# The first layer's selective scan and its experts in one block, the expert products cut into pieces

**Profiler page.** How to read it: one execution, slowest core, us unless ns; L and a number is a source line. 1 busy time by engine, 2 the same in 40 slices (tenths; PEclk the granted TensorE clock), 3 DMA queues, 4 the chain that set the end, 5 groups by cost and what they waited for, 6 DMA issues and landing times. The chain is left out here.

```text
span 1051.3 us, 13014 instructions; the slowest of 8 cores (1036.3 to 1051.3 us)
## 1 busy us (share of the span) xinstructions
PE 825.1 (78%) x4169; PEld 609.1 (58%) x4169; DVE 649.4 (62%) x1415; ACT 470.1 (45%) x960; POOL 317.7 (30%) x362
## 2 busy tenths in 40 slices
PE   2366794476788979889798897998576996689996
PEld 1121353254677557775577765797455885467775
DVE  3999445768784586855877658754424666246731
ACT  4344112474545655556555556533322333225542
POOL 1599000049985045750356603500010000000000
PEclk9599897678999999999999999999896998679998
DMA  5000003100300003000020020000098200200000
GB/s 150 0 1 1 0 1 86 41 1 21 101 22 1 21 1 101 21 1 21 1 93 30 1 74 14 2 1 2 10 373 222 80 1 0 91 1 1 1 2 10
DMA packets 17299, 42.03 MB, mean 40 GB/s; under 512 B 7376, under 2 KB 8688, under 8 KB 15184
## 3 DMA queue, kind: packets, MB, share of 16 engines
q1 hardware_dynamic: 15568, 30.86, 10.1%
q0 software_dynamic: 1664, 10.34, 3.0%
HBM read 36.67 MB, written 0.26 MB: 35 GB/s over the span
## 5 line engine op out<-in xcount | busy, mean ns | idle before, releaser
L1438 POOL TENSOR_SCALAR_AFFINE_SELECT dr_L<-dr_L 128x512 f32<-128x512 f32 x16 | 10.3, 648 | 266.7 <-DVE dr_L L1517 266.7
L980 PE MATMUL bank<-dr_W,dr_X 128*128 128x128 f32 x384 | 55.1, 288 | 31.2 <-DVE dr_W L1547 31.2
L980 PEld LDWEIGHTS bank<-dr_W,dr_X 128*128 128x128 f32 x384 | 49.2, 197 | 45.9 <-DVE dr_W L1547 43.1
L1499 DVE SCALAR_TENSOR_TENSOR dr_qkv<-bank,dr_cw,dr_qkv 128x511 f32<-128x511 f32 (+2 forms) x96 | 71.2, 747 | 7.5 <-ACT dr_qkv L1224 5.1
L329 POOL TENSOR_TENSOR ma_dbx<-ma_u,ma_b_row 128x512 f32<-128x512 f32 x32 | 67.1, 2133 | 13.9 <-DVE ma_u L346 13.9
L1296 ACT ACTIVATE dr_X<-bank 128x256 f32<-128x256 f32 x96 | 35.8, 382 | 77.2 <-PE bank L966 77.1
L230 PE MATMUL bank<-ma_hc,ident 128*128 128x512 f32 x64 | 40.8, 729 | 35.3 <-DVE ma_hc L355 35.3
L917 PE MATMUL bank<-xn_fm,dr_wq 128*128 128x512 f32 x128 | 61.9, 611 | 3.1 <-DVE dr_A L1530 3.1
L1465 POOL COPY dr_Lc<-dr_L 128x256 f32<-128x256 f32 x96 | 52.5, 600 | 8.6 <-PE bank L970 8.6
L479 PE MATMUL bank<-e_part,e_w 128*128 128x512 f32 (+1 forms) x200 | 53.3, 412 | 0.6 <-DVE shared L645 0.6
L362 DVE TENSOR_TENSOR_SCAN ma_h<-ma_da,ma_dbx 128x512 f32<-128x512 f32 x32 | 46.3, 1446 | 5.1 <-POOL ma_dbx L329 1.2
(11 more groups left out here) (370 smaller groups left out, 2279.8 us busy)
## 6 DMA issues: line engine op xcount, KB each, us to landing
e_w<-in_e_w POOLq DMA_DIRECT2D x4, 1328.0 KB, 15.7
dr_wq<-in_dr_wq SPq DMA_DIRECT2D x4, 1024.0 KB, 5.6
e_w<-in_e_w POOLq DMA_DIRECT2D x1, 2560.0 KB, 24.8
e_w<-in_e_w SPq DMA_DIRECT2D x1, 2048.0 KB, 10.1
dr_wg<-in_dr_wg SPq DMA_DIRECT2D x4, 512.0 KB, 7.1
dr_wo<-in_dr_wo SPq DMA_DIRECT2D x4, 512.0 KB, 4.1
mla_wo<-in_mla_wo SPq DMA_DIRECT2D x1, 2048.0 KB, 10.9
mla_wqn<-in_mla_wqn SPq DMA_DIRECT2D x1, 1536.0 KB, 9.3
```

Source lines behind the costliest of these rows:

```text
L980: last = pe.matmul(ps[WB[j]][:, HW + q * P:HW + (q + 1) * P], X[:, j, q, :], W[:, j, of_pair(q)], start=True, stop=True)
L1499: ins = dve.scalar_tensor_tensor(out=qkv[:, i, n:], in0=ps[TILE[i]][:, 0:S - n], scalar=cw[:, i, 3 - n:4 - n], in1=qkv[:, i, n:], op0=ALU. ...
```

**Starting point.**

| what | value |
|---|---|
| median of 3 runs | 1049.81 us (1046.0 to 1055.24) |
| profiled execution | 1052.98 us, span of its slowest core 1051.3 us |
| busy in the span | PE 78%, VectorE 62%, ScalarE 45%, GpSimd 30% |
| first layer, norm | from 5.9 us |
| first scan step (VectorE) | 40.68 us |
| last read-out ends | 110.6 us |
| experts' block, first VectorE instruction | 116.40 us |
| last VectorE instruction of the update | ends at 168.2 us |
| next layer's norm, first VectorE instruction | 169.01 us |
| window 48 to 124 us | PE 52.9, VectorE 60.5, ScalarE 25.0, GpSimd 58.4 us busy; granted clock 0.90 |
| window 26 to 48 us | PE 4.8, VectorE 20.1 us busy; granted clock 0.50 |
| window 134 to 180 us | PE 31.8, VectorE 25.6 us busy; granted clock 0.88 |

**Reference program.**

```python
xn = layernorm(x)
# the selective scan: delta, B and C are projections of xn
delta = softplus(xn @ W_x[:64].T @ W_dt.T + b_dt)
h[t] = exp(delta[t] * A) * h[t-1] + delta[t] * B[t] * xn[t]   # 16 states
s[t] = sum_over_states(C[t] * h[t]) + D * xn[t]
# the experts, on the same xn
w = top2_of_softmax(xn @ router.T)
f = sum_e w[:, e] * ((silu(xn @ gate[e]) * (xn @ up[e])) @ down[e])
x = x + s * silu(f)
```

**Modification.**

`mamba` and the first layer's call of `experts` give way to `mamba_and_experts`, one block with its norm inside. The router's products and the choice of two experts come ahead of the scan's projections, the gate and up products of expert 0 behind them. In the loop over 32 steps TensorE has one piece of an expert behind each reduction: gate, up, and two halves of down; VectorE has the two half additions and the product `hid` in two of four steps, and ScalarE the silu of the gate. `da` has 6 slots instead of 4, B one bank instead of two, the down products one bank instead of four. The rectified sum `rz` moves from VectorE to ScalarE, and the last gating reads the turned result from PSUM instead of a copy. `layer_norm` is cut into functions with the same content (`norm_rows`, `norm_deviation`, `turn_rows`, `keep_turned`), which both the new block and the other layers call. The diff, cut to its core:

```diff
+def mamba_and_experts(nc, g, d, E, M, weights):
...
     NS, R = 16, 64
-    M = R + 2 * NS
+    MX = R + 2 * NS
+    W = 16
+    NI = K2 * NS
+    DA = 6
...
+        da, dbx, h, hc = sb("da", [P, DA, S]), sb("dbx", [P, 4, S]), sb("h", [P, 2, S]), sb("hc", [P, 4, S])
...
+        pairs = [late[0], (wx[:], d["ma_wx"]), (wdt[:], d["ma_wdt"]), (bdt[:], d["ma_bdt"]), (na[:], d["ma_alog"]), (dp[:], d["ma_d"])]
+        Y_, B_, C_, GATE, UP, DOWN = (1, 2), 3, (5, 6), 0, 7, 4
+        y_ps = [ps[n] for n in Y_]
...
+            @block.tensor
+            def _(pe):
+                turn_rows(pe, g)
+                pe.wait_ge(sig["load"], 16 * len(pairs))
+                pe.wait_ge(ln["fm"], K2)
+                for t in range(CH):
+                    for k in range(K2):
+                        last = pe.matmul(ps[DOWN][:, t * E:(t + 1) * E], xn_fm[:, k, t * P:(t + 1) * P], router[:, k, :], start=(k == 0), stop=(k == K2 - 1))
+                last.then_inc(ex["lg"], 1)
+                for k in range(K2):
+                    last = pe.matmul(ps[GATE][0:MX, :], wx[:, k, :], xn_fm[:, k, :], start=(k == 0), stop=(k == K2 - 1))
+                last.then_inc(sig["xp_ps"], 1)
+                pe.wait_ge(sig["xp"], 1)
+                for k in range(K2):
+                    pe.matmul(y_ps[k][:], wdt[:, k, :], xp[0:R, :], start=True, stop=True).then_inc(sig["dt_ps"], 1)
...
+                    n, k = i // K2, i % K2
+                    pe.wait_ge(sig["hc"], i + 1)
+                    if n == 0:
+                        pe.wait_ge(sig["rz"], k + 1)
+                    pe.matmul(y_ps[k][:], ident[:], hc[:, i % 4, :], start=(n == 0), stop=(n == NS - 1)).then_inc(sig["y_used"], 1)
...
+                def spread_b(n):
+                    if n >= 1:
+                        pe.wait_ge(sig["b_row"], n)
+                    spread(n, B_, "b_bc")
...
+                def expert_gate(e):
+                    if e == 0:
+                        pe.wait_ge(sem["weights"], 16 * len(late[1:]))
+                    else:
+                        pe.wait_ge(ex["act"], e)
+                    for k in range(K2):
+                        last = pe.matmul(ps[GATE][:], w13[:, k, 0, e * M:(e + 1) * M], xn_fm[:, k, :], start=(k == 0), stop=(k == K2 - 1))
+                    last.then_inc(ex["a"], 1)
+                def expert_up(e):
+                    if e >= 1:
+                        pe.wait_ge(ex["h"], e)
+                    for k in range(K2):
+                        last = pe.matmul(ps[UP][:], w13[:, k, 1, e * M:(e + 1) * M], xn_fm[:, k, :], start=(k == 0), stop=(k == K2 - 1))
+                    last.then_inc(ex["b"], 1)
+                def expert_down(e, half):
+                    pe.wait_ge(ex["h"], e + 1)
+                    if e == 0 and half == 0:
+                        pe.wait_ge(ex["score"], CH)
+                    else:
+                        pe.wait_ge(ex["acc"], 2 * (2 * e + half))
+                    for n in range(2):
+                        t = 2 * half + n
+                        last = pe.matmul(ps[DOWN][:, n * D:(n + 1) * D], hid[:, e % 2, t * P:(t + 1) * P], w2[:, e, :],
+                                         start=(n == 0), stop=True, skip_group_check=True)
...
+                pe.wait_ge(sig["xp"], 1)
+                expert_gate(0)
+                expert_up(0)
+                pe.wait_ge(sig["rows2"], 1)
+                spread_b(0)
+                spread_c(0)
+                spread_b(1)
+                spread_c(1)
+                expert_gate(1)
+                expert_down(0, 0)
+                expert_up(1)
+                spread_b(2)
+                expert_down(0, 1)
+                for i in range(NI):
+                    n, k = i // K2, i % K2
+                    if k == 0 and n + 3 < NS:
+                        spread_b(n + 3)
+                    reduce(i)
+                    if k == 1 and n + 2 < NS:
+                        spread_c(n + 2)
+                    e, piece = i // 4, i % 4
+                    if piece == 0 and e + 2 < E:
+                        expert_gate(e + 2)
+                    elif piece == 1 and e + 2 < E:
+                        expert_up(e + 2)
+                    elif piece >= 2 and e + 1 < E:
+                        expert_down(e + 1, piece - 2)
...
             @block.scalar
             def _(act):
+                norm_deviation(act, g, norm)
+                act.preload_act_table_set("natural_log_exp_and_others")
                 act.wait_ge(sig["load"], 16 * len(pairs))
...
+                keep_turned(act, g)
+                act.wait_ge(ex["neg"], 1)
+                for t in range(CH):
+                    act.activation(vals[:, t, 0:E], ps[DOWN][:, t * E:(t + 1) * E], ACT.Exp, bias=nm[:, t:t + 1]).then_inc(ex["score"], 1)
...
+                def logarithm(k):
+                    act.wait_ge(sig["w"], k + 1)
+                    act.activation(lz[:, k, :], wz[:, k, :], ACT.Ln).then_inc(sig["lz"], 1)
+                    act.activation(rz[:, k, :], y_ps[k][:], ACT.Relu, bias=bdt[:, k:k + 1]).then_inc(sig["rz"], 1)
...
+                def silu(e):
+                    act.wait_ge(ex["a"], e + 1)
+                    if e >= 2:
+                        act.wait_ge(ex["h"], e - 1)
+                    act.activation(sg[:, e % 2, :], ps[GATE][:], ACT.Silu).then_inc(ex["act"], 1)
...
+                act.activation(rows[0:2 * NS, :], rest[BC, :], ACT.Copy).then_inc(sig["rows2"], 1)
+                logarithm(1)
+                row_of_b(0)
+                silu(0)
+                row_of_b(1)
+                act.wait_ge(sig["na"], 2)
+                for i in range(NI):
+                    n, k = i // K2, i % K2
+                    if k == 1 and n + 2 < NS:
+                        row_of_b(n + 2)
+                    if n == 0:
+                        act.wait_ge(sig["dt"], k + 1)
+                    if i >= DA:
+                        act.wait_ge(sig["h"], i - DA + 1)
+                    act.activation(da[:, i % DA, :], dt[:, k, :], ACT.Exp, scale=na[:, k, n:n + 1]).then_inc(sig["da"], 1)
+                    if i == 4:
+                        silu(1)
+                    if i > DA and (i - DA - 1) % 4 == 0 and (i - DA - 1) // 4 + 2 < E:
+                        silu((i - DA - 1) // 4 + 2)
+                gates_of_row(act, sig, gate, lambda t: acc[:, t, :], lambda t: act.wait_ge(ex["acc"], CH * (E - 1) + t + 1))
...
+                dve.wait_ge(ex["lg"], 1)
+                for t in range(CH):
+                    dve.max(m8[:, t, :], ps[DOWN][:, t * E:(t + 1) * E]).then_inc(ex["top"], 1)
+                dve.wait_ge(ex["top"], CH)
+                dve.tensor_scalar(nm[:], m8[:, :, 0], -1.0, None, ALU.mult).then_inc(ex["neg"], 1)
...
+                eo.link(dve.tensor_tensor(ssum[:], m8[:, :, 0], m8[:, :, 1], ALU.add))
+                eo.link(dve.reciprocal(ssum[:], ssum[:]))
...
+                    dve.tensor_scalar(w[:, t, 0:E], mr[:, t, 0:E], ssum[:, t:t + 1], None, ALU.mult).then_inc(ex["w"], 1)
...
+                def hidden(e):
+                    dve.wait_ge(ex["act"], e + 1)
+                    dve.wait_ge(ex["b"], e + 1)
+                    if e >= 2:
+                        dve.wait_ge(ex["down"], 2 * (e - 1))
+                    dve.tensor_tensor(hid[:, e % 2, :], sg[:, e % 2, :], ps[UP][:], ALU.mult).then_inc(ex["h"], 1)
+                def add(e, half):
+                    dve.wait_ge(ex["down"], 2 * e + half + 1)
...
                     for n in range(2):
...
+                        t, y = 2 * half + n, ps[DOWN][:, n * D:(n + 1) * D]
+                        if e == 0:
+                            dve.tensor_scalar(acc[:, t, :], y, w[:, t, 0:1], None, ALU.mult).then_inc(ex["acc"], 1)
+                        else:
+                            dve.wait_ge(ex["acc"], CH * (e - 1) + t + 1)
+                            dve.scalar_tensor_tensor(out=acc[:, t, :], in0=y, scalar=w[:, t, e:e + 1], in1=acc[:, t, :],
+                                                     op0=ALU.mult, op1=ALU.add).then_inc(ex["acc"], 1)
+                small(0)
+                small(1)
+                join(0)
+                hidden(0)
+                join(1)
+                dve.wait_ge(ex["w"], CH)
+                for i in range(NI):
+                    dve.wait_ge(sig["da"], i + 1)
+                    dve.wait_ge(sig["dbx"], i + 1)
+                    if i >= 2:
+                        dve.wait_ge(sig["hc"], i - 1)
+                    dve.tensor_tensor_scan(h[:, i % 2, :], da[:, i % DA, :], dbx[:, i % 4, :], 0.0, ALU.mult, ALU.add
+                                           ).then_inc(sig["h"], 1)
+                    if i >= 1:
+                        read_out(i - 1)
+                    e, piece = i // 4, i % 4
+                    if piece == 0:
+                        add(e, 0)
+                    elif piece == 1:
+                        if e + 1 < E:
+                            hidden(e + 1)
```

(172 more changed lines are left out.)

212 lines of the change are left out of this document (61 added, 151 removed).

**Forecast.** VectorE was taken to bound the sums over states, TensorE the experts' stage. Gain 52 - 19 - 5 - 4 = 24, up to 28 us if the tail overlaps, taken as 27: 1023 us, range 1013 to 1034.

**After the run.** New time over old: 0.9894, so faster.

The changed kernel takes 1042.35 us in the median of 7 runs against 1050.32 us before, ratio 0.9894 (95% interval 0.987 to 0.9918): about 11 us faster. The ratios here, unlike the medians, leave out executions in which cores of the chip ran at a lower clock than usual and took longer. The profiled execution took 1039.69 us, the span of its slowest core, again core 2, is 1038.0 us. Compared are core 2 before and core 2 after.

The account below looks back on a forecast made before the run.

Parts of the forecast that it names:

- the experts' stage of 52 us removed: First layer, from 116.4 to 168.3 us with router and update: the experts running by themselves go away, 52 us gained.
- The limit before: VectorE bounds the sums over states, 2.1 us per step; TensorE bounds the experts, 3.60 + 1.89 us each plus gaps.
- Work moved onto VectorE: Joint loop: per expert one product of 0.69 us and additions of 1.66 us, over eight experts 18.8 us.
- Waiting in the joint loop: VectorE's additions wait for half down products behind other work in TensorE's order: 0.7 us per expert, 5 us in all.
- The tail: After the loop: gains gating and update, about 4 us that the removed stage also had; less if it overlaps.
- The head: Before the first steps: 2 us saved by fewer blocks and the moved rectified sum, given back by weights' arrival and products.
- The way to the slower side: Joint loop: TensorE's granted clock falls to its lower level, 70 us more, giving 1090 us; chance of slower 0.04.

**Why the prediction was wrong.**

Forecast were a gain of 27 us and a time of 1023 us, range 1013 to 1034 us: the experts' stage of 52 us removed, less VectorE's added work, a little waiting and a longer tail. Measured were 1042.35 us against 1050.32 us, ratio 0.9894, and in the first layer a gain of 10.5 us on the slowest core. There the measured terms are 52.6 us removed, less 18.7 us of VectorE work, 21.1 us of waiting and 2.5 us in the head, the tail being unchanged, which is 10.3 us.

- **The limit before.** VectorE was said to bound the loop over states and TensorE the experts' stage. Both bore out: the old loop had VectorE busy for 64.8 of 69.9 us, and the whole 52.6 us between the scan's tail and the next norm went away. The reading of 3.60 + 1.89 us "plus gaps" for an expert was too long: one expert followed another every 5.16 us on TensorE (136.15, 141.31, 146.47 us), as the two durations overlap. It does not enter the gain.
- **Work moved onto VectorE.** Forecast 18.8 us, measured 18.7 us (busy 83.4 against 64.8 us). Durations of the same operations in another stage of the same trace carried over.
- **Waiting in the joint loop: the step that failed.** Forecast 0.7 us per expert and 5 us in all, for VectorE's additions waiting for TensorE's half down products, from an order that was followed on TensorE's list only. Those waits came to 2.9 us. Measured was 21.1 us more idle time than before; the wait left out, 20.6 us, stands before the product of silu and up, where VectorE waits for ScalarE. This is the main cause of the small gain. ScalarE had the silu behind a decay and a copied row of B. The product that spreads this row over the partitions stood on TensorE behind a half down product, which waited for VectorE's addition out of a single PSUM bank, and behind a reduction (the product that adds a step's read-out into its bank), which waited for VectorE's read-out; both ways took about as long. Each time, 1.10 us of half product, 0.38 of spread, 0.60 of copy, 0.71 of decay, 1.28 of table load and 0.60 of silu followed one another after VectorE's own addition, 4.7 us together, while VectorE had 1.8 us of scan and read-out to do. With the silu moved one decay earlier and nothing else changed, the period (the time of four steps, over the five middle groups of the loop) fell from 13.98 to 10.81 us and the kernel took 0.9754 of the time before (0.9666 to 0.9842), about 26 us of gain. With the row's spread ahead of the half product instead, the period was 13.04 us and the ratio 0.9829. TensorE's clock was not the cause: two of the changed kernel's five groups ran wholly at the full clock and took 14.18 and 13.84 us.
- **ScalarE's table loads.** They were not in the forecast at all. Each is 1.28 us, two per expert in the loop, 18 us in all; one of the two is on the chain. With a copy in place of the silu and no loads the waits fell from 20.6 to 11.3 us. ScalarE was busy for only 34.5 of 69.9 us in the five middle groups of four steps, so its share of busy time gives no hint. The Trainium skill ("ScalarE: Activation LUTs", section "Table sets: the hidden batching unit") advises to batch activations by set; here the trace shows that such a switch can also be hidden whole, with the loads kept and no wait left in those groups, once the silu stood one decay earlier.
- **The tail.** Forecast as 4 us more, or nothing if it overlaps, which the 27 us counted on; it takes 5.8 us, as long as the old scan's tail, so nothing was added. ScalarE's gating runs during the last steps, and the two copies out of PSUM of the old tail, 1.37 us on ScalarE, are gone.
- **The head.** Forecast even, measured +2.5 us: 0.8 us because the norm starts later (the constants landed at 5.8 instead of 5.1 us), another 1.0 us because the scan's projection ends later on TensorE, behind the router's products, and 0.7 us after that, about what the product `e_h` of expert 0 takes on VectorE (0.68 us) ahead of the first step.
- **The way to the slower side.** The clock was to fall to its lower level in the joint loop. It was 0.77 in the first 22 us and 0.93 in the next 72, so mostly at the upper of its two levels (2.4 GHz). The fear was not empty, though: with half of the gate and up products left out it was 0.79, and the first layer got 7.3 us longer than in the changed kernel.

The prediction was right on both limits and on the work; it left ScalarE's in-order list out. With the silu put where it doesn't wait for VectorE, the kernel ran at 1024.76 us in its profiled execution. That this is near the forecast 1023 us does not bear the forecast out: it needs an order that the changed kernel does not have.

**What to carry to other kernels.**

When two stages are woven together, work out for each operation of the new stage what stands ahead of it in its engine's list, and what that waits for, on every engine it crosses; a chain that comes back to the engine it is to feed can set the period, whatever the busy shares are. Issue the step with the long latency (a table load and its activation) as soon as its operand is ready, ahead of work whose operand comes late. Before a link of such a chain is taken out, look for a second one of the same length: here the half product waited for an addition and, over the list ahead of it, for a read-out, and putting the row ahead of it saved 1 us of 14 and not 2.

**What the runs showed of the hardware.**

**Less work, lower clock.** With the gate and up products halved, TensorE's granted clock in the five middle groups of the loop went from 0.93 to 0.79 and the time of four steps from 13.98 to 15.14 us. In three kernels with full products and shorter groups it was 1.00: with the silu one decay earlier (10.8 us), with a copy in its place (12.5 us), and with the row's spread ahead of the half product (13.0 us). What made it fall stays open. TensorE stood idle for 19.5 of 75.7 us with the halved products and for 3.7 of 54.0 us with the silu moved, which would fit gaps as the cause. But it stood idle for 14.0 of 65.2 us at a clock of 1.00 with the spread moved, and for 14.6 of 69.9 us at 0.93 in the changed kernel. Within that kernel the first of the five groups, with a wait of 1.78 us for the silu on TensorE, had 0.86, and the fourth, with 2.01 us, had 1.00.

**GpSimd and VectorE.** GpSimd's product `dbx` (the scan's input) takes 1.27 us in the joint loop, where no scan is under way when it starts, and 2.19 us in the old loop, where products and scans followed without gaps. The other way round, from the timeline of the kernel after:

```profile
68.60 1.27 POOL L445 TENSOR_TENSOR ma_dbx<-ma_u,ma_b_row 128x512 f32<-128x512 f32 x1 [4.70 <-DVE ma_h L534]
...
69.17 1.78 DVE L534 TENSOR_TENSOR_SCAN ma_h<-ma_da,ma_dbx 128x512 f32<-128x512 f32 x1
```

The scan at 69.17 us starts during GpSimd's product (68.60 to 69.87) and takes 1.78 us, ending 1.08 us after it; the scan at 75.20 us meets none and takes 1.21 us. Two scans of four are long and two are short, 1504 ns in the mean against 1446 ns before. By the Trainium skill ("SBUF — State Buffer", section "Who interferes with whom") a VectorE instruction with two SBUF inputs and a GpSimd instruction that reads SBUF contend, and the order of issue decides which of them blocks. The trace agrees: the scan, the later one, takes about its time alone (1.08 against 1.21 us) counted from the end of the product, and the product keeps its 1.27 us.

**The table load** is 1283 ns in every row of the joint loop, as the Trainium skill has it ("ScalarE activation tables: per-element evaluation and per-set limits", section "What a function is on this engine"). The activation follows at once: load at 78.01 for 1.28 us, silu at 79.31 us.
